# Second transformer block of a small ViT: head masks folded into TensorE, sums moved to TensorE, copies moved to ScalarE

## The diff under test

- Contexts: `v2` holds the values of each head at a stride of 96 columns with zeros around them, cleared by GpSimd in the space of the old logits. For each head one matmul of 18 columns takes a window of `v2` and adds into the same PSUM columns: 12 small matmuls a group take the place of 2 of 108 columns. VectorE copies the sum instead of masking and reducing.
- Mixing: `spread` holds only the shares, written by ScalarE; a matmul of the identity with `m2` adds the rows themselves. ScalarE copies `m2`, VectorE adds the values' bias only.
- Residual: a matmul of the identity with `mixed` opens the scatter's sum; VectorE takes its moments from PSUM, ScalarE copies `h3`.
- The keys' bias is added by ScalarE in two activations. The queries' bias, head mask and scale are two fused VectorE instructions. `unrouted` is computed by GpSimd.
- The order of the steps on ScalarE, VectorE and GpSimd changes with it; TensorE's does not.

```diff
@@ -160,13 +159,13 @@
             flat = qk_all[0:p, lo:lo + n]
             return flat.rearrange("p (g n) -> p g n", g=shape[0])
 
-        qk2, vm2 = spent(GT, G, 2 * E), sb("vm2", [MIXP, G, 2 * E])
+        qk2, m2 = spent(GT, G, 2 * E), sb("m2", [MIXP, G, E])
+        v2 = [logits[:].rearrange("p u n -> p (u n)")[:, b * 3 * QUAD * GT:b * 3 * QUAD * GT + H2 * EH] for b in range(2)]
         k2_t = sb("k2_t", [EH + 3, G, 2, GT])
-        q2 = sb("q2", [EH, G, 2, GS])
         q2_heads = sb("q2_heads", [EH + 3, G, 2, HS[0]])
         exp2, probs2 = spent(HS[0], G, 2 * GT), spent(HS[0], G, 2 * GT)
         negmax2, den2, den2_inv = (sb(n, [HS[0], G, 2]) for n in ("negmax2", "den2", "den2_inv"))
-        probs2_t, own = spent(GT, G, 2 * HS[0]), spent(EH, G, 2 * HS[0])
+        probs2_t = spent(GT, G, 2 * HS[0])
         ctx2_t = sb("ctx2_t", [EH + 1, G, 2, WIDE])
         attn2 = sb("attn2", [WIDE, G, E])
         mix_kept = sb("mix_kept", [GT, G, E])
...
@@ -411,6 +411,10 @@
                 pool.wait_ge(wf_hi_ready, 1)
                 pool.tensor_tensor(w_f_lo[:], w_f0[:], w_f_hi[:].bitcast(F32), ALU.subtract).then_inc(wf_lo_ready, 1)
 
+            def clear_v2(b):
+                pool.wait_ge(probs_ready, 3 * (b + 1))
+                pool.memset(v2[b], 0.0).then_inc(v2_zeroed, 1)
+
             def ln2(g):
                 n = ROWS[g]
                 pool.wait_ge(ve2_done, g + 1)
@@ -422,6 +426,13 @@
                 pool.tensor_scalar(shift2[0:n, g:g + 1], mv2[0:n, g, 0:1], rstd2[0:n, g, 0:1], -1.0, ALU.mult, ALU.mult).then_inc(shift2_done, 1)
                 pool.wait_ge(shift2_done, g + 1)
                 pool.tensor_scalar(n2[0:n, g], h2[0:n, g], rstd2[0:n, g, 0:1], shift2[0:n, g:g + 1], ALU.mult, ALU.add).then_inc(n2_ready, 1)
+
+            def keep_mask(g):
+                n = ROWS[g]
+                pool.wait_ge(less_done, g + 1)
+                pool.wait_ge(tied_done, g + 1)
+                pool.tensor_scalar(unrouted[0:n, g:g + 1], n_less[0:n, g:g + 1], n_tied[0:n, g:g + 1], float(SEL),
+                                   ALU.add, ALU.is_ge).then_inc(unrouted_ready, 1)
 
             def softmax_2(g):
                 n, s = ROWS[g], HS[g]
...
@@ -575,9 +591,36 @@
                 act.wait_ge(qk2_done, g + 1)
                 act.copy(qk2[0:n, g], y_bank(g, n, 0, 2 * E)).then_inc(qk2_copied, 1)
 
+            def copy_m2(g):
+                n = ROWS[g]
+                act.wait_ge(vm2_done, g + 1)
+                act.wait_ge(v2_ready, g + 1)
+                if g == 0:
+                    act.wait_ge(m_padded, 1)
+                act.copy(m2[0:n, g], bank(VM_BANK, n, E, E)).then_inc(m2_ready, 1)
+
+            def bias_k2(g):
+                n = ROWS[g]
+                act.wait_ge(k2_turned, g + 1)
+                act.wait_ge(ld_vecs, 16)
+                for k in range(2):
+                    act.activation(k2_t[0:EH, g, k, 0:n], y_bank(g, EH, k * n, n), ACT.Identity, bias=bk[:, k:k + 1]).then_inc(k2t_ready, 1)
+
+            def lay_spread(g):
+                n = ROWS[g]
+                act.wait_ge(share_done, g + 1)
+                if g == 0:
+                    act.wait_ge(padded, PADS)
+                act.activation(spread[0:n, g, 0:n], mine[0:n, g, 0:n], ACT.Copy, scale=share[0:n, g:g + 1]).then_inc(spread_ready, 1)
+
+            def copy_h3(g):
+                n = ROWS[g]
+                act.wait_ge(stats3_done, g + 1)
+                act.copy(h3[0:n, g], y_bank(g, n, SCAT_AT, E)).then_inc(h3_copied, 1)
+
             def copy_selt(g):
                 n = ROWS[g]
-                act.wait_ge(q2_ready, g + 1)
+                act.wait_ge(q2h_ready, 2 * (g + 1))
                 act.copy(sel_t[:, g, 0:n], x_bank(g, WIDE, SELT_AT, n)).then_inc(selt_copied, 1)
 
...
@@ -657,34 +700,46 @@
             copy_qk2(0)
             round_n2(1)
             copy_ctx1(1, 2)
+            copy_m2(0)
             copy_qk2(1)
-            keep_unrouted(0)
+            bias_k2(0)
+            lay_spread(0)
             copy_selt(0)
             round_n2(2)
+            lay_spread(1)
+            keep_unrouted(0)
+            bias_k2(1)
             copy_selt(1)
             exp_score(2)
             exp_2(0)
+            copy_m2(1)
             exp_2(1)
             copy_qk2(2)
             keep_unrouted(1)
             copy_p2(0)
             copy_p2(1)
+            bias_k2(2)
+            copy_m2(2)
             copy_selt(2)
+            lay_spread(2)
             copy_attn2(0)
             copy_attn2(1)
             exp_2(2)
+            copy_h3(0)
+            copy_h3(1)
             copy_p2(2)
             round_n3(0)
             round_n3(1)
+            keep_unrouted(2)
             load_gelu()
             copy_attn2(2)
             gelu(0, 0)
-            keep_unrouted(2)
             gelu(0, 1)
             gelu(0, 2)
             gelu(0, 3)
             gelu(0, 4)
             gelu(0, 5)
+            copy_h3(2)
             round_n3(2)
             gelu(1, 0)
             gelu(1, 1)
...
@@ -837,8 +892,6 @@
                     dve.wait_ge(padded, PADS)
                 dve.tensor_scalar(sel[0:n, g, 0:SLOTS[g]], cst("slot", n)[:, 0:SLOTS[g]], n_less[0:n, g:g + 1], n_tied[0:n, g:g + 1],
                                   ALU.subtract, ALU.is_equal).then_inc(sel_ready, 1)
-                dve.tensor_scalar(unrouted[0:n, g:g + 1], n_less[0:n, g:g + 1], n_tied[0:n, g:g + 1], float(SEL),
-                                  ALU.add, ALU.is_ge).then_inc(unrouted_ready, 1)
 
             def share_scores(g):
                 n = ROWS[g]
@@ -852,33 +905,28 @@
                 dve.reciprocal(total_inv[0:n, g:g + 1], total_e[0:n, g:g + 1]).then_inc(total_inv_done, 1)
                 dve.wait_ge(total_inv_done, g + 1)
                 dve.tensor_tensor(share[0:n, g:g + 1], score[0:n, g:g + 1], total_inv[0:n, g:g + 1], ALU.mult).then_inc(share_done, 1)
-                dve.wait_ge(share_done, g + 1)
-                dve.scalar_tensor_tensor(out=spread[0:n, g, 0:n], in0=mine[0:n, g, 0:n], scalar=share[0:n, g:g + 1], in1=ident[0:n, 0:n],
-                                         op0=ALU.mult, op1=ALU.add).then_inc(spread_ready, 1)
-
-            def copy_vm2(g):
+
+            def bias_v2(g):
                 n = ROWS[g]
                 dve.wait_ge(vm2_done, g + 1)
                 if g == 0:
                     dve.wait_ge(ld_more_rows, 16)
-                    dve.wait_ge(vm_padded, 1)
-                dve.tensor_tensor(vm2[0:n, g], bank(VM_BANK, n, 0, 2 * E), bv_none[0:n], ALU.add).then_inc(vm2_copied, 1)
-
-            def bias_k2(g):
-                n = ROWS[g]
-                dve.wait_ge(k2_turned, g + 1)
-                dve.tensor_tensor(k2_t[0:EH, g, :, 0:n], y_bank(g, EH, 0, 2 * n).rearrange("p (k t) -> p k t", k=2),
-                                  bk.unsqueeze(2).broadcast_to([EH, 2, n]), ALU.add).then_inc(k2t_ready, 1)
+                if g < 2:
+                    dve.wait_ge(v2_zeroed, g + 1)
+                else:
+                    dve.wait_ge(pv2_done, 1)
+                dve.tensor_tensor(v2[g % 2][0:n].rearrange("p (h n) -> p h n", h=H2)[:, :, 0:D2], bank(VM_BANK, n, 0, E).rearrange("p (h d) -> p h d", h=H2),
+                                  bv[0:n].rearrange("p (h d) -> p h d", h=H2), ALU.add).then_inc(v2_ready, 1)
+
 
             def q2_by_head(g):
                 s = SLOTS[g]
                 dve.wait_ge(gather_done, g + 1)
-                dve.tensor_tensor(q2[:, g, :, 0:s], x_bank(g, EH, GATHER_AT, 2 * s).rearrange("p (k s) -> p k s", k=2),
-                                  bq.unsqueeze(2).broadcast_to([EH, 2, s]), ALU.add).then_inc(q2_ready, 1)
-                dve.wait_ge(q2_ready, g + 1)
-                wide = [EH, 2, HC, s]
-                dve.tensor_tensor(q2_heads[0:EH, g, :, 0:HC * s].rearrange("p k (h s) -> p k h s", h=HC), q2[:, g, :, 0:s].unsqueeze(2).broadcast_to(wide),
-                                  cst("headq", EH).unsqueeze(1).unsqueeze(3).broadcast_to(wide), ALU.mult).then_inc(q2h_ready, 1)
+                wide = [EH, HC, s]
+                for k in range(2):
+                    dve.scalar_tensor_tensor(out=q2_heads[0:EH, g, k, 0:HC * s].rearrange("p (h s) -> p h s", h=HC),
+                                             in0=x_bank(g, EH, GATHER_AT + k * s, s).unsqueeze(1).broadcast_to(wide), scalar=bq[:, k:k + 1],
+                                             in1=cst("headq", EH).unsqueeze(2).broadcast_to(wide), op0=ALU.add, op1=ALU.mult).then_inc(q2h_ready, 1)
 
             def max_2(g):
                 n, s = ROWS[g], HS[g]
@@ -891,23 +939,15 @@
                 dve.wait_ge(exp2_ready, 2 * (g + 1))
                 dve.reciprocal(den2_inv[0:s, g], den2[0:s, g]).then_inc(den2_inv_ready, 1)
 
-            def own_ctx2(g):
+            def copy_ctx2(g):
                 s = SLOTS[g]
                 dve.wait_ge(pv2_done, g + 1)
-                wide = [EH, 2, HC, s]
```

(109 more changed lines are left out.)

## The program it belongs to

```python
# block 2 of the model, the part the change touches; H = 12 heads of 16, D = 192
normed = _ln(hidden_states, g1, b1)
scores = sigmoid(einsum('bld,d->bl', normed, Wr) + br)
_, idx = top_k(-scores, 6)                  # 6 of 37 tokens are routed to attention
q, kk, v = heads of (normed @ Wq + bq), (normed @ Wk + bk), (normed @ Wv + bv)
probs = softmax(q kk / sqrt(16))
attn_out = (probs v) @ Wo + bo
w = scores / (sum(scores) + 1e-06)
pooled = einsum('bl,bld->bd', w, normed)
mix_out = (normed + scores * pooled) @ Wm + bm
h = hidden_states + where(attn_mask, attn_out, mix_out)
return h + gelu(_ln(h, g2, b2) @ W1 + bf1) @ W2 + bf2
```

## Baseline

| | before |
|---|---|
| time, median of 3 | 102.85 us (102.78 to 109.47) |
| profiled execution, span of the slowest core | 101.7 us (cores 98.3 to 101.7) |
| TensorE matmul busy | 83.7 us, 82% |
| VectorE busy | 61.6 us, 61% |
| ScalarE busy | 40.6 us, 40% |
| GpSimd busy | 38.8 us, 38% |

### Profiler output for the unedited kernel

One profiled execution on the slowest core, in us unless ns is written; L12 is line 12 of the kernel. 1 busy time (PEld: TensorE's weight loads), 2 busy tenths in 40 slices (PEclk: granted clock), 3 DMA queues, 4 the chain that ended last, 5 costly groups with the idle time before them and its releaser, 6 DMA issues.

```text
span 101.7 us, 1659 instructions; the slowest of 8 cores (98.3 to 101.7 us)
## 1 busy us (share of the span) xinstructions
PE 83.7 (82%) x539; PEld 73.8 (73%) x539; DVE 61.6 (61%) x183; ACT 40.6 (40%) x130; POOL 38.8 (38%) x63
## 2 busy tenths in 40 slices
PE   5955994699699958689997899599984589999980
PEld 5843983588598947588895888399862459999960
DVE  0002279933896795799878997895987970612110
ACT  0500056129544494976522230173424165533220
POOL 7300152306904908773953910202602981600000
PEclk9999999759999999999999999966999855799998
DMA  2989999202999990000000000000000000001100
GB/s 30 309 176 263 247 230 221 65 0 35 261 220 264 249 251 20 0 3 6 0 0 0 0 0 6 0 0 0 3 0 3 0 0 6 0 0 34 34 0 22
DMA packets 4284, 7.53 MB, mean 74 GB/s; under 512 B 1090, under 2 KB 2590, under 8 KB 4276
## 3 DMA queue, kind: packets, MB, share of 16 engines
q1 hardware_dynamic: 3748, 6.68, 27.3%
q10 hardware_dynamic: 528, 0.75, 3.1%
HBM read 7.20 MB, written 0.23 MB: 73 GB/s over the span
## 4 chain that ended last, share of the span: by engine, by line
PE 42%; DVE 23%; DMA 10%; POOL 8%; issue 7%; ACT 4%; SPq 2%; DVEq 0%; POOLq 0%
DMA w_v<-in_w_v 10%; PE pair L1341 6%; PE pair L1184 4%; POOL w_qk_lo L375 4%; PE pair L1172 3%; DVE w_v_hl L726 3%; DVE logits L764 2%; POOL bias L382 2%; DVE negmax L767 2%; DVE probs_t L779 2%; PE pair L1297 2%; DVE n L923 2%; PE pair L1323 2%; PE pair L1324 2%; PE pair L1282 2%
## 5 line engine op out<-in xcount | busy, mean ns | idle before, releaser
L554 ACT ACTIVATE logits<-logits,negmax 111x111 f32<-111x111 f32 (+1 forms) x24 | 8.7, 368 | 2.7 <-DVE negmax L767 2.7
L1060 PE MATMUL pair<-w_tok,x_t 128*111 128x192 f32 (+1 forms) x36 | 7.2, 349 | 2.6 <-DMA x_t<-in_x_t 2.5
L1184 PE MATMUL pair<-w_o,ctx_t 96*111 96x192 f32 (+1 forms) x48 | 8.7, 328 | 0.1
L1060 PEld LDWEIGHTS pair<-w_tok,x_t 128*111 128x111 f32 (+1 forms) x36 | 5.9, 179 | 3.7 <-DMA x_t<-in_x_t 2.0
L1184 PEld LDWEIGHTS pair<-w_o,ctx_t 96*111 96x111 f32 (+1 forms) x48 | 7.3, 165 | 0.6 <-ACT ctx_t L560 0.4
L390 POOL TENSOR_TENSOR probs<-logits,den_inv 111x444 f32<-111x444 f32 (+1 forms) x6 | 5.1, 844 | 6.8 <-DVE den_inv L772 6.8
L616 ACT ACTIVATE x_t<-pair,vecs 128x222 f32<-128x222 f32 (+1 forms) x12 | 4.6, 385 | 6.7 <-PE pair L1326 6.4
L705 DVE BATCH_NORM_STATS2 stats<-pair 111x6 f32<-111x192 f32 (+1 forms) x3 | 1.1, 361 | 9.6 <-PE pair L1064 9.6
L1341 PE MATMUL pair<-w_ff,x_t 128*111 128x192 f32 (+1 forms) x36 | 6.8, 331 | 0.0
L1172 PE MATMUL pair<-probs_t,v 111*96 111x111 f32 (+1 forms) x48 | 5.6, 258 | 1.3 <-DVE probs_t L779 1.3
L1172 PEld LDWEIGHTS pair<-probs_t,v 111*96 111x96 f32 (+1 forms) x48 | 4.9, 163 | 2.2 <-issue 1.2
(11 more groups left out here) (186 smaller groups left out, 263.6 us busy)
## 6 DMA issues: line engine op xcount, KB each, us to landing
w_qk<-in_w_qk SPq DMA_DIRECT2D x2, 384.0 KB, 8.8
w_tok<-in_w_tok ACTq DMA_DIRECT2D x2, 288.0 KB, 4.6
w_o<-in_w_o SPq DMA_DIRECT2D x1, 576.0 KB, 5.1
w_ff<-in_w_ff SPq DMA_DIRECT2D x1, 576.0 KB, 8.3
rows<-in_rows SPq DMA_DIRECT2D x1, 420.0 KB, 8.3
w_v<-in_w_v SPq DMA_DIRECT2D x2, 192.0 KB, 7.9
w_qk<-in_w_qk SPq DMA_DIRECT2D x2, 192.0 KB, 10.6
w_qk<-in_w_b SPq DMA_DIRECT2D x1, 384.0 KB, 4.8
```

Source lines behind the costliest of these rows:

```text
L554: act.activation(exp1[0:n, u, i * n:(i + 1) * n], logits[0:n, u, i * n:(i + 1) * n], ACT.Exp, bias=negmax[0:n, u, i:i + 1], accum_out=den1 ...
L1060: pe.matmul(out, x_of(g, c), w_tok[:, c], start=(c == 0), stop=False)
L1184: mm = pe.matmul(bank(WO_BANK, n, 0, E), ctx1_t[:, hd, cols(g)], w_o[:, hd], start=(hd == 0), stop=(hd == H1 - 1))
```

## Timing with the edit

Change in run time: +12.1%.

| | before | after |
|---|---|---|
| time, median of 5 | 102.85 us (102.53 to 109.47) | 115.22 us (114.79 to 115.96) |
| after over before | | 1.121, 95% interval 1.1171 to 1.1249 |
| span of the slowest core | 101.7 us | 113.0 us |
| TensorE matmul busy | 83.7 us, 539 instructions | 95.3 us, 611 instructions |
| VectorE busy | 61.6 us | 55.9 us |

The account below looks back on a forecast made before the run. From 62 to 80 us the chain was taken to run mostly through TensorE. Costs 2.7 + 0.7 + 1.0 + 0.6 + 0.5 + 0.3 less 0.4 gave 5.4 us, less about 1 us: 107.2 us, range 103.3 to 110.2.

Parts of the forecast that it names:

- The direction: Whole kernel: work moves from VectorE to TensorE, the engine with less room; slower by over 2% at 80% chance.
- a fuller TensorE as the way to a better clock: Up to 80 us: VectorE waits set the pace, denser TensorE keeps full clock; ends near 100.5 us; 8% faster by over 2%.
- The number of instructions: Contexts of groups 0 and 1: 24 instructions instead of 4, about 1.75 us against 0.39 a group; +2.7 us.
- the longer product against the mask and the sum: Group 2 contexts: TensorE's longer product takes away the gain from VectorE's dropped mask and reduction; nothing counted.
- The wait of the next values projection: The copy freeing the values' bank now follows group 2's rounding on ScalarE; next values projection about 1 us later.
- The copy of the second group's mixing rows: On ScalarE, the mixing-row copy sits ahead of exponentials and key copies; about 0.6 us.
- The last group's mixing copy ahead of the attention copy: On ScalarE in group 2, the mixing-row copy sits ahead of the attention copies; about 0.5 us.
- The identity products of mixing: Two identity products on TensorE for mixing, 0.33 us each, add 0.7 us.
- The clearing on GpSimd: Clearing the value tiles on GpSimd may delay a normalisation by 0.3 us.
- The deduction: From the summed cost, about 1 us taken off for overlapping waits and gaps near 78 us that absorb delay.

## Review

### Why the prediction was wrong

The direction was right, and the reason in part, that work goes from VectorE to the fuller TensorE. But the time was forecast at 107.2 us (103.3 to 110.2) and came out at 115.22 us. The main cause is the narrow context products: 72 instructions that stream 18 or 12 columns each, in place of 12 that stream 108 or 72. With them alone added to the kernel before, the time was 113.72 us against 103.05 us; with them alone taken out of the kernel after, it was 108.04 us. The rest is three new waits for ScalarE: with those moved away as well, it was 103.26 us against 103.13 us of the kernel before.

**The step that failed: the clock was left out of the sum.** The prediction costed every product at full clock, and no term of its sum was for a fall of the clock. It even named a fuller TensorE as the way to a better clock and 100.5 us. The trace after shows the opposite: TensorE was busy 5.97 of 6.00 us between 72 and 78 us, most of it in products that stream 18 columns each, and the granted clock went from 1.00 to 0.50, from 2.4 to 1.2 GHz, at about 76 us. On the slowest core it stayed there until some 96 us, through projections, scatter and normalisation. Two pairs of runs show that it is the few columns that bring the clock down, and not the number of instructions. With the same 24 instructions a group streaming 108 columns instead of 18, the second group took 2.38 us instead of 3.91, and the time fell from 115.22 to 112.54 us. With ScalarE's waits moved away in both, 108 columns took 108.38 us and 18 columns 114.33 us: 6.0 us, most of the 8.0 us by which the forecast fell short. The waits are not the cause of the fall: with them moved away TensorE was busy 5.78 of 6.00 us ahead of it, and the clock fell on four of eight cores all the same. Why few columns do this is not shown. The Trainium skill, page "TensorE: Matmul & The Clock Gate", section "What's actually happening", says that the clock has two states and that the low one is the default, which activity releases. The trace agrees on the two levels (0.50 and 1.00), and adds that the clock can fall while the profile calls TensorE busy.

**The number of instructions: the size was nearly right, the third group was left out.** The prediction took 0.07 us for an 18-column instruction, from one start-to-start distance among larger products, and so 1.4 us more for a group on each of two groups, 2.7 us. In a row of 24 at full clock they follow each other every 0.085 us (2.03 us from the first to the next step), which is 1.6 us more than the 0.39 us of before. At half clock it is 0.16 us. A 108-column one takes 0.095 us in the same way (2.27 us for 24), so columns hardly count. The Trainium skill, the same page, section "LDWEIGHTS (loading the stationary operand)", puts a weight load at its columns over 1.2 in ns. An estimate from it for 96 columns is 80 ns; the trace has 85 ns between starts at full clock, and 156 ns at half. For the last group the prediction set the longer product against the mask and the sum that VectorE no longer makes, and counted nothing. That saved some 0.5 us by the rows (0.64 us of mask and sum on the chain before, a copy of 0.18 us after). The products took 3.90 us instead of 0.73, and the turning of both finished groups stood behind them on TensorE. Three groups at about 1.6 us would be 4.8 us, an estimate from these distances. With contexts put back against wide products, both with ScalarE's waits moved away, the number costs 5.1 us (103.26 to 108.38 us), where 2.7 us had been forecast.

**The waits for ScalarE: right in kind, one missed.** The wait of the next values projection for the scaling of the mixed rows was forecast at 1 us and measured 0.97 us. The copy of the second group's mixing rows, forecast at 0.6 us, shows as an idle time of 0.36 us. The last group's mixing copy ahead of the attention copy, forecast at 0.5 us, cost 1.28 us with the contexts put back; in the kernel after it is hidden behind the slow TensorE. Missed altogether was the copy of the last group's h3, set behind six gelus in ScalarE's list, where VectorE's addition had made h3 as soon as the sum was there. In the kernel after its statistics were done at 97.43 us and the copy began at 100.19 us. Moving three steps in the list (the scaling, the attention copy, the h3 copy) returned 4.8 us with the contexts put back (108.04 to 103.26 us); the forecast had 2.1 us for all waits. The h3 copy was not moved alone: what is left of the 4.8 us beside 0.97 and 1.28 us is an estimate of 2.5 us for it. On the kernel after the same three moves returned only about 1 us (115.22 to 114.33 us), as its slowest cores run at 1.2 GHz through that stretch in any case.

**The identity products and the clearing were cheap.** The identity products of mixing were forecast at 0.7 us. With the contexts put back and the three steps moved, all that stays of the change costs 0.1 us in the medians and at most 1.3% by the interval. The clearing on GpSimd was forecast at 0.3 us. The 1.06 us clear pushed the power behind it from 51.48 to 51.95 us, but that took 1.02 us instead of 1.30, and VectorE's next step began 0.18 us later than before, no more than the 0.2 us by which the whole trace was later there.

**The deduction was half right.** 1 us was taken off for waits that overlap and for gaps near 78 us. The waits do overlap with the slower TensorE: moving them returns 4.8 us with the contexts put back and about 1 us in the kernel after. But the gap absorbed little: TensorE waited 2.02 us for the last group's softmax before and still 1.62 us after.

### What to carry to other kernels

Folding a mask and a sum into many narrow matmuls trades VectorE work, which may be off the path, for TensorE instructions that here cost 0.085 us each with 96 columns of weights, whether they stream 18 columns or, at 0.095 us, 108. Before such a trade, count every group whose products stand ahead of something else on TensorE, and then ask what the clock will do: here a row of narrow products between dense stages halved it on 16 of 24 cores, and on the slowest core for 20 us. And when a step moves to another engine, its place in that engine's list matters as much as its length: three steps of 0.3 to 0.4 us, set a few places too late, cost 4.8 us.

### What the runs showed of the hardware

- The clock can fall while TensorE is 96 to 100% busy. In one execution of the kernel after with three of ScalarE's steps moved, four cores fell at 72 to 76 us and four held to 80 us; that is 110.2 to 112.2 us against 104.4 to 106.5 us of span. Why these cores and not those stays open.
- With 18 columns a product the second group's 24 instructions ran at the lower clock on 16 of 24 profiled cores, with 108 columns on none of 16.
- On the slowest core of the kernel after the clock stayed low through stages of 192-column products with a 1.6 us gap among them, and rose some 1.6 us into the feed-forward, at about 96.4 us. On six of the other seven cores it rose to full between 83.9 and 86.2 us, ahead of or in that same gap, and fell again at 87.4 to 89.6 us, in the last group's narrow products.
- Streaming more columns than needed (108 instead of 18 a product) made the kernel with the three moves faster: 114.33 to 108.38 us. Whether fewer columns than 108 would do wasn't tried.
